# Layer 1 experts' lists: one-hot rows made by VectorE and ScalarE instead of GpSimd, VectorE and ScalarE

## The edit

GpSimd makes no one-hots any more. VectorE makes `tile_hot` pair by pair, with comparison and scaling in one instruction, and three of the eight pairs of `row_hot`. ScalarE makes the other five: `Square(iota - row)` for each pair into a scratch (`far`), then one `Relu(1 - far)` over all five. `k.eps[:, 2:3]` holds 1.0.

```diff
--- before.py
+++ after.py
@@ -1746,12 +1746,12 @@
     LOGITS, COUNTS, WT, EFF, PREFIX, TOTALS, LIST = 4, 5, 6, 4, 5, 6, 7
     XT, UP, AT, Y = 0, 2, 4, 6
     MAP = slice(E, 2 * E)
-    GETS, PUTS, BACK, WEIGHS = 4, 4, 8, 8
+    GETS, PUTS, BACK, WEIGHS, HALF = 4, 4, 8, 8, 4
     U32, BF16, F16 = mybir.dt.uint32, mybir.dt.bfloat16, mybir.dt.float16
     names = ("w_in", "sim_in", "up_in", "logits_ready", "rows_turned", "rows_staged", "table_in", "shifted", "probs_exp",
              "weights_ready", "masks_ready", "wt_ready", "wt_copied", "counts_ready", "sim_ready", "made", "map_ready",
              "eff_ready", "eff_copied", "chosen_ready", "prefix_ready", "owner_ready", "owner_turned", "owner_known",
-             "places_ready", "tiles_hot", "tiles_named", "first_rows_hot", "last_rows_hot", "listed", "list_ready", "x_turned", "xt_copied", "up_ready",
+             "places_ready", "lacks_ready", "hot_made", "rows_hot", "listed", "list_ready", "x_turned", "xt_copied", "up_ready",
              "silu_done", "a_ready", "a_turned", "at_copied", "y_ready", "y_copied", "weigh_made", "combined", "x_added",
              "front_w_in", "front_cols_in", "front_wo_in", "front_w_hi", "front_w_lo", "front_h_hi", "front_h_lo")
     s = {n: k.sem("l1f_" + n) for n in names}
@@ -1793,8 +1793,7 @@
         owner_of = sb("owner_of", [1, P], I32)
         place = sb("place", [P, TT * TOP])
         place_i = sb("place_i", [P, 3, TT * TOP], I32)
-        tile_of = sb("tile_of", [P, TT, TOP], F16)
-        row_of = sb("row_of", [P, TT, TOP], F16)
+        tile_at = sb("tile_at", [P, TT, TOP])
         row_at = sb("row_at", [P, TT, TOP])
         back_at = sb("back_at", [P, TT * TOP], U32)
 
@@ -1813,10 +1812,11 @@
         back = staged
         lent = k.h[:].rearrange("p b (t f) -> p (b t) f", f=D)
         xg, yb = lent[:, 0:GETS], lent[:, GETS:GETS + PUTS]
-        hot, tile_hot = ([k.h[:, b].bitcast(F16)[:, n * T:(n + 1) * T].rearrange("p (g q) -> p g q", g=TOP)
-                          for b in range(DB)] for n in range(2))
+        ROWS_BY_DVE = 3
+        row_lack = sim[:].rearrange("p (t j) -> p t j", t=TT)
+        far = k.h[:, 0].bitcast(F16)[:, T:T + (TOP - ROWS_BY_DVE) * P].rearrange("p (g q) -> p g q", q=P)
+        tile_hot = [k.h[:, b].bitcast(F16)[:, 0:T].rearrange("p (g q) -> p g q", g=TOP) for b in range(DB)]
         row_hot = [m.bitcast(F16)[:, 0:T].rearrange("p (g q) -> p g q", g=TOP) for m in (wt[:], norm.rs[:])]
-        ROWS_ON_POOL = 3
         W_HI, W_LO, FLAT = 2, 6, Front.PROJ * D * DB
         LN_FROM, LN_EACH, LAST_STEP = 2 * TOP, 2 * TOP, 2 * TOP * 5 + 2
         spent = up[:].rearrange("p e b n -> p (e b n)")
@@ -1870,14 +1870,6 @@
                                                    base=0, pattern=[[-1, E]], channel_multiplier=1))
                 step.link(pool, pool.tensor_copy(mp[0:E], k.ident[0:E, 0:E]))
                 pool.sem_inc(s["sim_ready"], 1)
-                pool.wait_ge(s["places_ready"], 1)
-                for t in range(TT):
-                    if t >= 2:
-                        pool.wait_ge(s["listed"], t - 1)
-                    for j in range(ROWS_ON_POOL):
-                        last = pool.tensor_scalar(row_hot[t % 2][:, j], iota[:], row_at[:, t, j:j + 1], None,
-                                                  ALU.is_equal)
-                    last.then_inc(s["first_rows_hot"], 1)
                 pool.wait_ge(s["table_in"], 16)
                 pool.wait_ge(s["list_ready"], 1)
                 for i in range(TILES):
@@ -1937,10 +1929,11 @@
                 pe.matmul(k.bank[0:1, TOTALS, P:2 * P], owner[:], k.ident[:], start=True, stop=True
                           ).then_inc(s["owner_turned"], 1)
                 for t in range(TT):
-                    pe.wait_ge(s["tiles_named"], t + 1)
-                    pe.wait_ge(s["first_rows_hot"], t + 1)
-                    pe.wait_ge(s["last_rows_hot"], t + 1)
                     for j in range(TOP):
+                        if j % HALF == 0:
+                            pe.wait_ge(s["hot_made"], (t * TOP + j) // HALF + 1)
+                        if j == ROWS_BY_DVE:
+                            pe.wait_ge(s["rows_hot"], t + 1)
                         last = pe.matmul(k.bank[:, LIST, 0:P], row_hot[t % 2][:, j], tile_hot[t % 2][:, j],
                                          start=(t == 0 and j == 0), stop=(t == TT - 1 and j == TOP - 1))
                     last.then_inc(s["listed"], 1)
@@ -2054,13 +2047,17 @@
                 act.wait_ge(s["chosen_ready"], 1)
                 act.activation(eff[:].rearrange("p t e -> p (t e)"), k.bank[:, EFF, :], ACT.Identity
                                ).then_inc(s["eff_copied"], 1)
-
+                act.wait_ge(s["lacks_ready"], 1)
                 for t in range(TT):
-                    act.wait_ge(s["tiles_hot"], t + 1)
+                    for j in range(ROWS_BY_DVE, TOP):
+                        last = act.activation(far[:, j - ROWS_BY_DVE], iota_half[:], ACT.Square,
+                                              bias=row_lack[:, t, j:j + 1])
+                    k.act_chain.link(act, last)
                     if t >= 2:
                         act.wait_ge(s["listed"], t - 1)
-                    act.activation(tile_hot[t % 2], hot[t % 2], ACT.Identity, scale=named[:, t:t + 1]
-                                   ).then_inc(s["tiles_named"], 1)
+                    act.activation(row_hot[t % 2][:, ROWS_BY_DVE:TOP], far, ACT.Relu, scale=-1.0, bias=k.eps[:, 2:3]
+                                   ).then_inc(s["rows_hot"], 1)
+                    act.wait_ge(s["rows_hot"], t + 1)
 
                 def silu(i):
                     act.wait_ge(s["up_ready"], i + 1)
@@ -2189,11 +2186,12 @@
                 step.link(dve, dve.tensor_copy(place_i[:, 0], place[:]))
                 dve.tensor_scalar(place_i[:, 1], place_i[:, 0], 7, None, ALU.arith_shift_right)
                 step.link(dve, dve.tensor_scalar(place_i[:, 2], place_i[:, 0], P - 1, None, ALU.bitwise_and))
-                dve.tensor_copy(tile_of[:].rearrange("p t j -> p (t j)"), place_i[:, 1])
-                dve.tensor_copy(row_of[:].rearrange("p t j -> p (t j)"), place_i[:, 2])
+                dve.tensor_copy(tile_at[:].rearrange("p t j -> p (t j)"), place_i[:, 1])
                 dve.tensor_copy(row_at[:].rearrange("p t j -> p (t j)"), place_i[:, 2]
                                 ).then_inc(s["places_ready"], 1)
                 dve.wait_ge(s["places_ready"], 1)
+                dve.tensor_scalar(row_lack[:].rearrange("p t j -> p (t j)"), row_at[:].rearrange("p t j -> p (t j)"),
+                                  -1.0, None, ALU.mult).then_inc(s["lacks_ready"], 1)
                 dve.wait_ge(s["made"], 1)
                 step.link(dve, dve.tensor_scalar(base[:], end[:], token[:, 0:1], None, ALU.is_le))
                 step.link(dve, dve.tensor_reduce(owner[:], base[:], AX.X, ALU.add))
@@ -2201,11 +2199,14 @@
                 for t in range(TT):
                     if t >= 2:
                         dve.wait_ge(s["listed"], t - 1)
-                    dve.tensor_tensor(hot[t % 2], over(iota_half[:], TOP), over(tile_of[:, t], P, 2), ALU.is_equal
-                                      ).then_inc(s["tiles_hot"], 1)
-                    part = slice(ROWS_ON_POOL, TOP)
-                    dve.tensor_tensor(row_hot[t % 2][:, part], over(iota_half[:], TOP - ROWS_ON_POOL),
-                                      over(row_of[:, t, part], P, 2), ALU.is_equal).then_inc(s["last_rows_hot"], 1)
+                    for j in range(TOP):
+                        last = dve.tensor_scalar(tile_hot[t % 2][:, j], iota_half[:], tile_at[:, t, j:j + 1],
+                                                 named[:, t:t + 1], ALU.is_equal, ALU.mult)
+                        if j < ROWS_BY_DVE:
+                            dve.tensor_scalar(row_hot[t % 2][:, j], iota_half[:], row_at[:, t, j:j + 1], None,
+                                              ALU.is_equal)
+                        if j % HALF == HALF - 1:
+                            last.then_inc(s["hot_made"], 1)
                 dve.wait_ge(s["owner_turned"], 1)
                 dve.tensor_copy(owner_of[:], k.bank[0:1, TOTALS, P:2 * P]).then_inc(s["owner_known"], 1)
                 dve.tensor_scalar(back_at[:], place[:], TILES * P - 1.0, None, ALU.min)
```

## The program it belongs to

```python
probs = softmax(x @ gate_weight.T)
top_val, top_idx = top_k(probs, 8)
...
rerouted = mapping[top_idx]
flat_e = rerouted.reshape(-1)
order = argsort(flat_e)
tok = order // 8
xs = x[tok]                                   # rows gathered in order of expert
gu = ragged_dot(xs, swap(gate_up_proj), group_sizes)
gate, up = split(gu, 2)
y = ragged_dot(silu(gate) * up, swap(down_proj), group_sizes)
out = zeros_like(x).at[tok].add(y * w[:, None])
```

## Baseline

| | before |
|---|---|
| time, median of 3 | 1687.96 us (1687.13 to 1690.74) |
| profiled execution | 1686.74 us, span 1685.0 us |
| busy PE / DVE / ACT / POOL | 1526.2 / 995.4 / 812.7 / 368.9 us |
| from 472 to 498 us: busy PE / DVE / ACT / POOL | 8.68 / 16.43 / 9.18 / 24.82 us |
| granted TensorE clock, 472 to 498 us | 0.50 |
| granted TensorE clock, 498 to 686 us | 0.97 |

### Profiler output for the unedited kernel

The page is one execution under the profiler, slowest core; times in us unless marked ns, Lnnn a source line. Parts: engine busy times, 40 slices in busy tenths (PEclk is TensorE's granted clock), DMA queues, the critical chain, the costliest instruction groups (busy, mean ns, idle before and its releaser), DMA issues. The chain is left out here.

```text
span 1685.0 us, 26919 instructions
## 1 busy us (share of the span) xinstructions
PE 1526.2 (91%) x8961; PEld 1230.1 (73%) x8962; DVE 995.4 (59%) x2349; ACT 812.7 (48%) x1782; POOL 368.9 (22%) x402
## 2 busy tenths in 40 slices
PE   8999999998729999676979998989999999999997
PEld 7777567776629998564627776867888898889665
DVE  4477272346655654344384345567777777777676
ACT  4677142343325555222755353346555566555443
POOL 3300000213076666573002121230000000000000
PEclk8999986999859999788989999999999999999999
DMA  4000040124705666431001025320000000000100
GB/s 138 14 14 1 1 160 10 38 77 111 313 25 179 187 187 184 154 104 56 1 0 38 20 70 139 93 74 20 20 19 0 19 19 19 0 19 0 50 0 25
DMA packets 56171, 109.33 MB, mean 65 GB/s; under 512 B 9937, under 2 KB 37457, under 8 KB 54458
## 3 DMA queue, kind: packets, MB, share of 16 engines
q1 hardware_dynamic: 45874, 82.10, 15.2%
q0 software_dynamic: 9168, 25.05, 5.3%
q10 hardware_dynamic: 1040, 1.05, 0.2%
HBM read 89.39 MB, written 18.78 MB: 64 GB/s over the span
## 5 line engine op out<-in xcount | busy, mean ns | idle before, releaser
L1886 POOL DMA_INDIRECT h_modulated<-l1f_rows,ln_rstd x127 | 119.8, 943 | 61.7 <-PE bank L1953 55.6
L3061 ACT ACTIVATE l_mem<-bank 128x129 f32<-128x129 f32 x240 | 66.4, 278 | 115.0 <-PE bank L2887 115.0
L2777 POOL COPY l_sg<-l_keys 128x512 f32<-128x512 f32 x32 | 24.2, 755 | 376.0 <-DVE l_keys L3174 376.0
L1973 PE MATMUL bank<-l1f_up,l1f_wt 128*128 128x192 f32 x508 | 104.8, 329 | 0.0
L2887 PE MATMUL bank<-l_dr,l_nkt 128*128 128x129 f32 x480 | 100.0, 293 | 1.3 <-DVE l_dr L3219 0.7
L2899 PE MATMUL bank<-l_mem,l_sg 128*128 128x129 f32 x480 | 95.4, 289 | 1.9 <-ACT l_mem L3061 0.5
L2800 PE MATMUL bank<-h_modulated,l_wo 128*128 128x128 f32 x512 | 89.3, 275 | 0.6 <-DVE h_modulated L3158 0.6
L3219 DVE SCALAR_TENSOR_TENSOR l_dr<-bank,l_inv,l_v 128x128 f32<-128x128 f32 x240 | 84.2, 351 | 8.5
L1973 PEld LDWEIGHTS bank<-l1f_up,l1f_wt 128*128 128x128 f32 x508 | 80.6, 192 | 0.1
L2887 PEld LDWEIGHTS bank<-l_dr,l_nkt 128*128 128x128 f32 x480 | 71.3, 189 | 12.3 <-DVE l_dr L3219 11.1
L2899 PEld LDWEIGHTS bank<-l_mem,l_sg 128*128 128x128 f32 x480 | 71.7, 190 | 10.4 <-ACT l_mem L3061 3.8
(11 more groups left out here) (630 smaller groups left out, 4314.7 us busy)
## 6 DMA issues: line engine op xcount, KB each, us to landing
l1f_y_rows<-h_modulated SPq DMA_DIRECT2D x127, 128.0 KB, 1.9
l1f_up<-in_l1f_up SPq DMA_DIRECT2D x8, 1536.0 KB
l_w<-in_l_w SPq DMA_DIRECT2D x9, 768.0 KB, 4.4
l1f_down<-in_l1f_down SPq DMA_DIRECT2D x4, 1536.0 KB, 22.1
wmod<-in_wmod SPq DMA_DIRECT2D x3, 1536.0 KB, 11.5
l2e_w<-in_l2f_win SPq DMA_DIRECT2D x14, 256.0 KB, 2.8
l_w<-in_l_wqk SPq DMA_DIRECT2D x8, 256.0 KB, 2.9
l0m_w<-in_l0f_win SPq DMA_DIRECT2D x8, 256.0 KB, 2.7
```

Of the source, the lines that this page charges most:

```text
L1886: pool.indirect_dma_start(xg[:, i % GETS], None, table, bass.IndirectOffsetOnAxis(ap=listing[:, ORDER[i]:ORDER[i] + 1], axis=0)).then_inc( ...
L1973: last = pe.matmul(k.bank[:, UP + i % 2, 0:2 * F], xt[:, i % 2, b], of_owner(up, i)[:, :, b, :], start=(b == 0), stop=(b == DB - 1))
L3061: act.activation(mem[:, a, (n + 1) % 2, 0:W1], k.bank[:, MEM + a, 0:W1], ACT.Identity).then_inc(s["mem_copied"], 1)
```

## Timing with the edit

Change in run time: -0.49%.

| | before | changed |
|---|---|---|
| time, median of 6 | 1691.08 us (1687.13 to 1692.53) | 1681.16 us (1678.37 to 1683.35) |
| profiled execution | 1686.74 us, span 1685.0 us | 1680.72 us, span 1679.0 us |
| places known to list complete | 26.6 us | 20.7 us |
| from 472 to 498 us: busy PE / DVE / ACT / POOL | 8.68 / 16.43 / 9.18 / 24.82 us | 12.45 / 17.88 / 16.59 / 5.35 us |

The ratio is 0.9951, with a 95% interval of 0.9932 to 0.9969: faster by 5 to 11.5 us. It is read from the timeline of the profile, from the end of VectorE's cast to `row_at` to the end of the last list product, and is the number that the experiments are compared by. In the kernel before it runs from 471.35 to 497.94 us. (The window row of the changed kernel has its gathers in it already, which is all of GpSimd's 5.35 us.)

The account below looks back on a forecast made before the run. GpSimd was taken to bound the list stage before, ScalarE after at about 2.35 us per tile over eight tiles plus 0.7 us of last products; 6.7 us saved gave 1681.2 us, range 1678.4 to 1684.6.

Parts of the forecast that it names:

- GpSimd as the bound before: List steps of layer 1's experts: GpSimd never idle, busy 24.82 of 26 us; stretch 26.5 us, 3.3 us per tile.
- ScalarE as the bound after: List steps after the change: ScalarE's squares, Relu and two waits cost 2.1 to 2.5 us per tile, say 2.35.
- The five squares: ScalarE's five 128x128 squares per tile: 1.2 to 1.6 us together.
- The 0.22: Lower end of the assumed spacing of ScalarE's squares, 0.22 to 0.30 us, from small activations of 0.31 us.
- The Relu: ScalarE's one 128x640 Relu per tile: 0.8 us, scaled down from 1.15 us for 128x1024 in 16 bits.
- the two waits: ScalarE's waits per tile, for the squares' results and for the Relu: about 0.1 us together.
- VectorE at no more than 2.2 us per tile: VectorE's eleven small steps per tile, 0.20 us apart: at most 2.2 us, running beside ScalarE.
- The last five products: TensorE's products overlap other work, except the last five at the list's end: about 0.7 us.
- The sum, 6.7 us less: List complete near 491.2 us instead of 497.94: 6.7 us less.
- The saving passes to the end: Behind the list, nothing depends on anything but the gathers' start, so the saving should reach the kernel's end whole.
- The danger that Square and Relu would make ScalarE reload its tables: 16 loads of some 1.28 us: stretch 20 us longer than forecast, kernel about 1701 us; slower given 0.05.

## Review

### Why the prediction was right

The main cause is this. The list that the experts' gathers wait for was paced by GpSimd, which made three of the eight one-hot rows of each tile of tokens and was never idle, because VectorE's comparisons of two tensors held its steps up. The change gives its share to ScalarE and VectorE, and the list stage, from the places being known to the list being complete, falls from 26.6 to 20.7 us. The gathers start that much earlier, and those 5.9 us come off the kernel: it went from 1691.08 to 1681.16 us, ratio 0.9951 with an interval of 0.9932 to 0.9969, and 0.9969 (0.9956 to 0.9982) when it was measured again. The forecast was 1681.2 us.

- GpSimd as the bound before: right, and shown. With nothing changed but one row per tile on GpSimd instead of three, and seven on VectorE, the stage fell to 19.7 us. Why GpSimd was so slow the prediction did not ask; see below.
- ScalarE as the bound after, with 2.1 to 2.5 us per tile and 2.35 as the likeliest: it was 2.46. The five squares took 1.57 us, the upper end of the 1.2 to 1.6 reckoned, since each follows the last after 0.295 us, the top of the 0.22 to 0.30 taken. The 0.22 had little to stand on: it was the distance from an activation to the reading of its accumulator, and not to another activation. The Relu took 0.83 us against 0.8, and the two waits some 0.03 us each. With two more rows on ScalarE (3.26 us per tile) the stage grew to 27.3 us, and with its wait for the squares hidden (2.32 us per tile) it shrank to 19.7: the stage follows ScalarE's work. The Trainium skill, page "ScalarE: Activation LUTs", section "What ACT_TABLE_LOAD costs", gives 280 ns + 0.833 ns per element for an activation with one value per partition, and an overlap of 93 ns between two. By that it would be 387 ns for a square and 0.29 us from one to the next; the trace agrees, with 389 ns and 0.295 us.
- VectorE at no more than 2.2 us per tile, beside ScalarE: 2.27 us. The prediction took 0.20 us for each of eleven steps; the eight with two values took 0.22 and the three with one 0.16. That is still below ScalarE's 2.46, but with so little room that moving a fourth row to it gave nothing (21.0 us).
- The last five products, 0.7 us: 0.72 us.
- The sum, 6.7 us less: 5.9 us in the stage. The difference is ScalarE's 0.11 us per tile, times eight.
- The saving passes to the end: right as far as it can be seen. From the list's end to the end of the last gather it took 180.4 us before, and 180.0 and 179.7 us in the two profiles of the changed kernel, so at the last gather nothing of the saving is lost. Behind that, only the whole times speak: with one row on VectorE and seven on ScalarE the stage was about as long as before (27.3 against 26.6 us), and so was the kernel, 1.0000 (0.9977 to 1.0023), which is known to some 4 us.
- The danger that Square and Relu would make ScalarE reload its tables: it did not happen. The last table load ahead of the stage begins 26 us before the places are known, in both kernels, and between squares and Relu there are 0.03 us.

That the median fell by 9.9 us and not by 5.9 is not the work of the change as far as the runs show. In the first profile of the changed kernel the stage began 2.5 us earlier than before, ahead of all that was changed; in a second one it began at the same time as before (471.36 us), and the repeated comparison gave about 5 us (0.0031 of 1688.6). From the list's end to the last instruction, where all the kernels are alike, thirteen profiled executions took between 1179.8 and 1187.8 us.

That the forecast was met to 0.1 us is therefore luck. It took its 6.7 us from 1687.96 us, the median of the first three runs of the kernel before; all six gave 1691.08, and the fall of 9.9 us came out at the same place. The mechanism and the size of the step are as forecast, less 0.8 us, and the rest is spread from run to run.

What the reasoning had not seen is why GpSimd was so slow. Its three steps take 1.8 us per tile at their own pace (3 x 0.593) and took 3.2 (24 steps in 25.5 us), because VectorE's comparisons of two tensors stalled them: with all of VectorE's work in single steps no GpSimd step took over 0.71 us. That two inputs in SBUF matter here and not the length of the instruction shows elsewhere in the kernel before: the same GpSimd subtraction took 0.94 us beside a VectorE instruction of 0.69 us with both inputs in SBUF, and 0.74 us beside one of 0.69 us with one of them in PSUM. So the bound that the change removed was made by the two engines together, and a smaller edit would have done as much: the kernel before with one constant changed, one row on GpSimd, had a list stage of 19.7 us, shorter than the changed kernel's 20.7, at a ratio of 0.9965 (0.9939 to 0.9991).

### What to carry to other kernels

When several engines feed one product step by step, give the work in shares by each engine's measured time per step. Here the step time was that of the slowest engine in every variant, stalls included, and each gain ended where the next engine took over (ScalarE 2.46 us, VectorE 2.27 us right behind).

Before work is moved off GpSimd, look at the spread of its instruction times: here one and the same step took between 0.59 and 2.2 us in the kernel before, the sign that it was being stalled, and another division between the same engines did as much as the new algorithm.

Compare short instructions of VectorE by the distance from one start to the next. Their durations differed between two profiles of the same kernel (302 and 331 ns), the distance did not (0.22 us).

For a stage of 1 to 2% of a kernel, compare the stage in the traces and not the whole times alone: the single times of the kernel before varied by 18 us, the stage of the changed kernel was 20.7 us in both of its profiles.

### What the runs showed of the hardware

- GpSimd's 128x128 comparison took 0.59 us at its quickest, 0.60 to 0.71 us beside VectorE's 16-bit steps with one tensor, and 2.2 us beside unbroken comparisons of two tensors (128x1024 and 128x896, 16 bits).
- What stalled GpSimd was a VectorE instruction with two inputs in SBUF, not a long one: 0.94 us for a 128x256 subtraction beside 0.69 us of such work, 0.74 us beside 0.69 us of work with one input in PSUM, and 0.73 to 0.74 us with VectorE idle.
- The disturbance goes the other way too, but weakly: where a GpSimd step began, VectorE's next single step came 0.05 to 0.14 us late (all work in single steps). A tile took VectorE 2.85 us so, where its steps alone make 2.60.
- VectorE's 128x128 comparisons in 16 bits followed each other after 0.16 us with one value per partition and after 0.22 us with two: the second value costs 0.06 us per instruction, over a third of the step.
- GpSimd pays more for the second value: 0.62 us with one, 0.85 to 0.89 us with two (means), both beside VectorE's single steps.
